# A two-block attention kernel: GpSimd's order of work, the order of the first loads, the order of the pipeline's fill, and 28 identity transposes on TensorE at the start

### What does this kernel compute?

```python
def _ln(x, g, b):
    m = jnp.mean(x, axis=-1, keepdims=True)
    v = jnp.mean(jnp.square(x - m), axis=-1, keepdims=True)
    return (x - m) * jax.lax.rsqrt(v + EPS) * g + b

def _attn(x, ctx, wq, wk, wv, wo, bo, heads):
    q, k, v = x @ wq, ctx @ wk, ctx @ wv          # split into heads of 8
    ...
    sim = jnp.einsum('bhid,bhjd->bhij', q, k) * scale
    a = jax.nn.softmax(sim, axis=-1)
    out = jnp.einsum('bhij,bhjd->bhid', a, v)
    ...
    return out @ wo + bo

h1 = _ln(x, n1_g, n1_b)
x = _attn(h1, h1, q1, k1, v1, o1_w, o1_b, heads) + x
h2 = _ln(x, n2_g, n2_b)
x = _attn(h2, context, q2, k2, v2, o2_w, o2_b, heads) + x
h3 = _ln(x, n3_g, n3_b)
proj = h3 @ ff_w1 + ff_b1
a, g = jnp.split(proj, 2, axis=-1)
x = a * jax.nn.gelu(g, approximate=False) @ ff_w2 + ff_b2 + x
```

### What does the change do?

On GpSimd, `midway` comes behind `normalise`, `place_v`, `add_bias` and `deviate` at the stages before i = 12 and stays ahead of them at i = 12 to 15. The first chunk of the self-attention weights is loaded from the queue of SyncE behind the first piece of x and the first vectors, and no longer from ScalarE's queue at the start. On VectorE `low_halves(i + 4)` ends stage i where `low_halves(i + 3)` stood behind the first reduction, and `residual` and two steps of `renormalise` move. ScalarE does `high_halves` ahead of the last exponential. On TensorE `turn_stack` stands ahead of `turn_h` and `project` in the stages of the fill, `project` stands ahead of `scores(i + 1, 2)` in the later ones, and for the first two items part 1 of the stack is turned into another bank, so that it needn't wait for the copy of part 0. TensorE makes 28 transposes of the identity, as soon as the identity is there, into a bank whose content nobody reads.

```diff
--- before.py
+++ after.py
@@ -35,6 +35,7 @@
 FF_TURNS = J - 3
 NORMS_AHEAD = range(J - 4, J + 3)
 AT_ONCE = 2
+AWAKE = 28
 VECTORS = ["L0_xattn_n1_g", "L0_xattn_n1_b", "L0_xattn_n2_g", "L0_xattn_n2_b", "L0_xattn_n3_g", "L0_xattn_n3_b",
            "L0_xattn_o1_b", "L0_xattn_o2_b", "L0_xattn_ff_b2", "L1_xattn_b_out"]
 
@@ -155,6 +156,7 @@
     def sync(sp):
         load_x(sp, 0)
         load_vectors(sp, 0, 2, M.norm1_loaded)
+        M.self_w.load(sp, d, 0)
         load_x(sp, 1)
         M.self_w.load(sp, d, 1)
         load_vectors(sp, 2, len(VECTORS), M.vectors_loaded)
@@ -438,7 +440,7 @@
 
         def order(i, at):
             at(split_max, i)
-            if i < J:
+            if J - LOOKAHEAD <= i < J:
                 midway(i)
             for j in projected(i):
                 if j >= 2:
@@ -446,7 +448,7 @@
             at(place_v, i)
             at(add_bias, i + 4)
             at(deviate, i - 3)
-            if i >= J:
+            if not J - LOOKAHEAD <= i < J:
                 midway(i)
             if i == -2:
                 pool.memset(blocks.qB[:, 1, :, :, :].bitcast(F32), 0.0).then_inc(qB_blank[1], 1)
@@ -482,7 +484,7 @@
             if j >= T_BUFS:
                 act.wait_ge(t_done, 5 * (j - T_BUFS + 1))
             a, b = TURN_PARTS[part]
-            bank = (TURN, TURN, TURN2)[part]
+            bank = (TURN, S[j] if j < 2 else TURN, TURN2)[part]
             act.activation(blocks.turned[:, j % T_BUFS, a:b, :], bank[:, 0:128 * (b - a)].rearrange("p (g n) -> p g n", n=N),
                            ACT.Copy).then_inc(turned_copied, 1)
 
@@ -515,8 +517,8 @@
             at(copy_turned, i + 3, 1)
             at(exps, i - 1, 3)
             at(copy_turned, i + 3, 2)
+            at(high_halves, i + 4)
             at(exps, i - 1, 4)
-            at(high_halves, i + 4)
             midway(i, 0)
             at(copy_aT, i - 2)
 
@@ -599,24 +601,24 @@
 
         def order(i, at):
             at(reduce_max, i, 4)
-            at(low_halves, i + 3)
             at(copy_max, i)
             midway(i, 0)
             at(divide, i - 2)
             at(reduce_max, i + 1, 0)
-            at(residual, i - 3)
             for j in projected(i):
                 at(copy_hT, j)
                 if j == 0:
                     split_weights(0)
             midway(i, 1)
+            at(residual, i - 3)
             at(reduce_max, i + 1, 1)
             at(renormalise, i - 3, 0)
+            at(renormalise, i - 3, 1)
             at(reduce_max, i + 1, 2)
-            at(renormalise, i - 3, 1)
             midway(i, 2)
+            at(renormalise, i - 3, 2)
             at(reduce_max, i + 1, 3)
-            at(renormalise, i - 3, 2)
+            at(low_halves, i + 4)
             if i == 1:
                 split_weights(1)
 
@@ -633,8 +635,8 @@
             if j >= 4:
                 pe.wait_ge(mT_ready, j - 3)
                 pe.wait_ge(turned_copied, 3 * (j - 1))
-            elif j == 3:
-                pe.wait_ge(turned_copied, 3)
+            elif j >= 2:
+                pe.wait_ge(turned_copied, 3 * (j - 1))
             if j >= 1:
                 pe.wait_ge(hT_ready, 2 * j)
             pe.transpose(TURN2[:, 256:384], norm.h[:, u, 0:D0], M.ident[:, :])
@@ -667,13 +669,14 @@
                 if j >= 6:
                     pe.wait_ge(aT_ready, j - 5)
             elif part == 1:
-                pe.wait_ge(turned_copied, 3 * j + 1)
+                if j >= 2:
+                    pe.wait_ge(turned_copied, 3 * j + 1)
             elif j + 1 < J:
-                pe.wait_ge(hT_ready, 2 * (j + 2) if j > 2 else min(6 + 2 * j, 8))
+                pe.wait_ge(hT_ready, 2 * (j + 2))
             else:
                 pe.wait_ge(mT_ready, j - 2)
             a, b = TURN_PARTS[part]
-            bank = (TURN, TURN, TURN2)[part]
+            bank = (TURN, S[j] if j < 2 else TURN, TURN2)[part]
             for n in range(a, b):
                 src, g = (qs, n) if n < GROUPS else (ks, n - GROUPS)
                 last = pe.transpose(bank[:, 128 * (n - a):128 * (n - a) + 128], src[:, 128 * g:128 * g + 128].bitcast(F32),
@@ -757,32 +760,32 @@
             at(scores, i + 1, 0)
             at(scores_turned, i - 1, 2)
             at(project_out, i - 3)
-            early = i < 0
-            if not early:
+            if i >= 0:
                 at(turn_h, i + 4)
             midway(pe, i, 1)
+            at(weighted, i - 1, 0)
             at(scores, i + 1, 1)
             at(scores_turned, i - 1, 3)
-            at(weighted, i - 1, 0)
-            for j in projected(i) if early else ():
-                at(turn_h, j)
+            at(turn_stack, i + 3, 1)
+            at(weighted, i - 1, 1)
+            at(turn_stack, i + 3, 2)
+            for j in projected(i):
+                if i < 0:
+                    at(turn_h, j)
                 at(project, j)
-            at(turn_stack, i + 3, 1)
+            midway(pe, i, 2)
             at(scores, i + 1, 2)
             at(scores_turned, i - 1, 4)
-            at(weighted, i - 1, 1)
-            at(turn_stack, i + 3, 2)
-            midway(pe, i, 2)
             at(weighted, i - 1, 2)
-            if not early:
-                at(project, i + 4)
+            at(turn_a, i - 2)
             at(scores, i + 1, 3)
-            at(turn_a, i - 2)
             at(weighted, i - 1, 3)
             at(scores, i + 1, 4)
             midway(pe, i, 3)
 
         pe.wait_ge(M.placed, 3)
+        for k in range(AWAKE):
+            pe.transpose(PV[:, 128 * (k % 4):128 * (k % 4) + 128], M.ident[:, :], M.ident[:, :])
         stages(order, FIRST, LAST)
 
     P = Programs()
@@ -1673,8 +1676,6 @@
 
         @block.scalar
         def _(act):
-            M.self_w.load(act, d, 0)
-
             def midway(i, point):
                 if point == 0 and i == J + 1:
                     M.load_table(act, ACT.Gelu)
```

### Where does the old version spend its time?

The page is one execution under the profiler, slowest core; times in us unless marked ns, Lnnn a source line. Parts: engine busy times, 40 slices in busy tenths (PEclk is TensorE's granted clock), DMA queues, the critical chain, the costliest instruction groups (busy, mean ns, idle before and its releaser), DMA issues.

```text
span 343.1 us, 7018 instructions; the slowest of 8 cores (338.4 to 343.1 us)
## 1 busy us (share of the span) xinstructions
PE 285.5 (83%) x2240; PEld 196.5 (57%) x2240; DVE 179.3 (52%) x512; ACT 187.1 (55%) x581; POOL 122.7 (36%) x318
## 2 busy tenths in 40 slices
PE   0186588987788778877989888999999999999995
PEld 0144353554454445544545556878877777877673
DVE  3422555556464455555676434323366666665673
ACT  7013446655565346545656743132687777777771
POOL 1772132255633554346445347603221330221100
PEclk9998669999999899999999999999999999999999
DMA  6903554544543234323343000000000000000000
GB/s 113 260 14 76 124 125 85 114 103 97 119 97 69 53 65 78 59 43 63 78 84 69 12 2 0 8 0 2 2 0 2 11 11 2 12 11 2 10 12 20
DMA packets 28004, 18.08 MB, mean 53 GB/s; under 512 B 2912, under 2 KB 26336, under 8 KB 27968
## 3 DMA queue, kind: packets, MB, share of 16 engines
q1 hardware_dynamic: 27824, 17.15, 23.4%
q10 hardware_dynamic: 144, 0.49, 0.6%
HBM read 6.16 MB, written 0.66 MB: 20 GB/s over the span
## 4 chain that ended last, share of the span: by engine, by line
PE 64%; POOL 11%; DVE 5%; SPq 4%; issue 4%; ACT 2%; DMA 2%; POOLq 0%; DVEq 0%; ACTq 0%
PE bank L717 5%; PE bank L679 5%; PE bank L1423 5%; PE bank L690 5%; PE bank L1420 5%; PE bank L1436 4%; PE bank L655 4%; PE bank L1022 3%; PE bank L1473 3%; DVE negmax_a L561 3%; PE bank L706 2%; PE bank L1395 2%; POOL h_a L230 2%; POOL xg_a L225 2%; SPq L356 2%
## 5 line engine op out<-in xcount | busy, mean ns | idle before, releaser
L561 DVE TENSOR_REDUCE negmax_a<-bank 128x4 f32<-128x512 f32 (+1 forms) x80 | 53.5, 671 | 34.6 <-PE bank L690 33.4
L486 ACT ACTIVATE turned_a<-bank 128x512 fp32r<-128x512 f32 (+1 forms) x48 | 25.1, 526 | 60.4 <-PE bank L679 58.5
L494 ACT ACTIVATE pT_a<-bank 128x512 f32<-128x512 f32 (+1 forms) x80 | 47.5, 596 | 12.2 <-PE bank L706 12.1
L1208 ACT ACTIVATE p_l<-bank,negmax_l 128x116 f32<-128x116 f32 (+1 forms) x128 | 44.7, 355 | 7.7 <-DVE negmax_l L1274 6.6
L690 PE MATMUL bank<-kB_a,turned_a 128*128 128x512 f32 x80 | 41.2, 519 | 0.0
L1274 DVE TENSOR_REDUCE negmax_l<-bank 96x2 f32<-96x256 f32 (+1 forms) x64 | 26.3, 410 | 28.4 <-PE bank L1420 15.4
L717 PE MATMUL bank<-pT_a,vpad_a 128*32 128x128 f32 (+1 forms) x640 | 33.7, 288 | 0.0
L706 PE MATMUL bank<-qB_a,turned_a 128*128 128x512 f32 (+1 forms) x80 | 29.9, 406 | 2.0 <-DMA qB_a<-mT_a 2.0
L640 PE MATMUL bank<-ident,h_a 128*128 128x128 f32 x16 | 5.6, 352 | 28.3 <-POOL hs_a L236 28.2
L679 PE MATMUL bank<-ident,qs_a 128*128 128x128 f32 x80 | 16.8, 312 | 11.9 <-DVE ks_a L552 11.6
L717 PEld LDWEIGHTS bank<-pT_a,vpad_a 128*32 128x32 f32 (+1 forms) x640 | 12.9, 108 | 22.7 <-issue 18.9
(11 more groups left out here) (181 smaller groups left out, 681.9 us busy)
## 6 DMA issues: line engine op xcount, KB each, us to landing
kB_a<-turned_a SPq DMA_DIRECT2D x64, 80.0 KB, 2.3
qB_a<-turned_a SPq DMA_DIRECT2D x64, 80.0 KB, 2.2
last_pack_sb<-in_last_pack SPq DMA_DIRECT2D x4, 340.0 KB, 3.9
ff_pack_sb<-in_ff_pack SPq DMA_DIRECT2D x4, 320.0 KB, 3.8
VEC<-in_vectors SPq DMA_DIRECT2D x1, 640.0 KB, 13.5
out<-yt_l SPq DMA_DIRECT2D x8, 80.0 KB, 1.6
qB_a<-mT_a SPq DMA_DIRECT2D x32, 10.0 KB
self_pack_sb<-in_self_pack ACTq DMA_DIRECT2D x1, 480.0 KB, 6.6
```

The costliest lines, as they stand in the source:

```text
L486: act.activation(blocks.turned[:, j % T_BUFS, a:b, :], bank[:, 0:128 * (b - a)].rearrange("p (g n) -> p g n", n=N), ACT.Copy).then_inc(tur ...
L494: act.activation(pT[0:keys(j), n % RING, :], T[n % 2][0:keys(j), :], ACT.Exp, scale=scale).then_inc(p_ready, 1)
L561: dve.tensor_reduce(negmax[:, j % 2, 4 * g:4 * g + 4], src, AX.X, ALU.max, negate=True).then_inc(s_reduced, 1)
L1208: last = act.activation(p[0:rows, u, c, at:at + cols], S[c % 2][0:rows, at:at + cols], ACT.Exp, bias=negmax[0:rows, m:m + 1], accum_out=su ...
```

### What were the times without the change?

| | before |
|---|---|
| time, median of 3 runs | 346.61 us (346.54 to 348.76) |
| profiled execution, its own time | 345.84 us |
| its span, slowest core (cores: 338.4 to 343.1) | 343.1 us |
| TensorE busy (PE) | 285.5 us, 83% |
| TensorE weight loads (PEld) | 196.5 us, 57% |
| ScalarE busy (ACT) | 187.1 us, 55% |
| VectorE busy (DVE) | 179.3 us, 52% |
| GpSimd busy (POOL) | 122.7 us, 36% |
| chain that ended last, by engine | PE 64%, POOL 11%, DVE 5%, SPq 4%, issue 4%, ACT 2%, DMA 2% |

### Did it help?

New time over old: 0.9494, so faster.

The kernel after takes 329.47 us, median of 4 runs (328.8 to 329.95), against 346.58 us for the kernel before in the same comparison. The ratio is 0.9494, with a 95% interval of 0.9449 to 0.9538: 5% faster, 17.1 us. The profiled execution's slowest core spans 327.1 us (343.1 before), and the eight cores 323.4 to 327.1 us. Every median and ratio in this text is of fast runs alone: in some executions a few cores run several us longer at a lower granted clock, as in two of the four with the old order of loads (335.71 and 336.41 us), and these are left out.

A forecast was written before the change was run, and what follows sets the result against it. The prediction took a loop through GpSimd, whose splits ahead of normalise left TensorE idle, to bound the attention stages. It summed 346.6 - 13.6 - 1 - 3 = 329.0 us and took 329.5 us, range 323.5 to 336.5.

The forecast's parts named there:

- TensorE's wait behind the splits: Attention stages 4 to 11: splits moved behind normalise take off nearly the whole TensorE wait, 8 x 1.7 = 13.6 us.
- 1 us at stage 3: Attention stage 3: moving the smaller piece of GpSimd's work gives about 1 us.
- GpSimd has the slack for the moved work: Attention stages: GpSimd keeps slack for the moved splits, being busy only 36% of the span.
- The feared loop: Attention stages: splits behind deviate delay the next split_max and maxima; with later first loads, 349 us; chance of slower 0.02.
- 3 us from the fill: Fill: stacks no longer cut in two, so keys' DMA and item 1's copies start earlier; 3 us over three stages.
- a next wait: Some stages will find another wait once the first is gone, so 329.5 us is taken in place of 329.0.
- 0 us for the 28 transposes: Start: the transposes fit before the first real work; a higher clock may not outlive the gap; 0 us, at best 3.
- 0 us for the loads: Start: loads carry the same bytes and VectorE still finishes all items' statistics ahead of the first hT; 0 us.

### Why was the prediction right, and where its sum was only right by balance?

The main cause of the measured outcome is GpSimd's order: in eight stages of the attention pipeline it worked through the weight splits for the feed-forward part before it normalised the item for which TensorE was waiting. With the splits put behind normalise and nothing else changed, the kernel took 327.15 us against 346.4, ratio 0.944 (0.9416 to 0.9465). With everything else of the change but not that edit it took 353.64 us. So this edit is enough for the whole gain, and without it there is none. The other parts together take about 2 us back on top of it (329.47 against 327.15); that difference is at the edge of the noise (0.9449 to 0.9538 against 0.9416 to 0.9465), and it is the sum of a gain in the fill and a loss in the stages, told below. A stage here runs from one turn_h to the next, turn_h being TensorE's transpose of the item that GpSimd has normalised.

- **TensorE's wait behind the splits, 1.7 us in each of eight stages, 13.6 us in sum.** Right in mechanism and close in size. The stage went from 10.73 to 9.15 us, and the stretch of eight stages from 87.2 to 73.1 us, 14.1 us less; 1.4 us of that is one stage of before that ran at a mean granted clock of 0.86, so the new order gave 12.7 us. The step took the wait as nearly all gone, and with the GpSimd edit alone it is: TensorE never waits for normalise there, the stage is 8.87 us, and the same stretch takes 71.0 us, 16.2 us less: 1.85 us a stage, and 1.4 us for the stage of before at a lower clock. In the whole change 0.27 us a stage is left, and 0.23 us for the split of the maxima.
- **1 us at stage 3, where a smaller piece of GpSimd's other work moved too.** 0.9 us by the traces (10.18 to 9.28 us).
- **GpSimd has the slack for the moved work.** Right, though the reason given, a busy share of 36% over the span, says little of these stages, in which GpSimd was busy 5.2 of 9.15 us. The split began 3.25 us behind turn_h and was over before the next maxima (GpSimd was idle 1.62 us ahead of them). The feared loop, splits that delay the next maxima, did not appear.
- **3 us from the fill, since the keys' DMA starts earlier.** The trace bears the mechanism out: that DMA was issued at 24.60 us in place of 27.88. The turn_h of stage 0, the first behind the fill, came 3.9 us earlier, but the two stages behind it took 1.5 us more, so 2.4 us were left; about half a microsecond of that 1.5 goes back to the term that comes next (stage 1 took 9.73 us, and 9.27 with that move undone). With the GpSimd edit and only the new start (loads, transposes, and TensorE's order in the fill), the kernel took 325.17 us against 327.15 for the edit alone. That is 2 us with overlapping intervals, and 3.3 us in the mean span of all cores (322.7 to 319.4). The order in the fill was not run by itself; that the gain is its own is inferred, since neither the loads nor the transposes showed an effect clear of noise.
- **The term that was missing.** The new place of VectorE's low_halves, ahead of the last reduction of the maxima, puts 0.55 us of work into the loop from scores through the maxima, GpSimd's split and its normalise, to turn_h. That costs 0.24 to 0.28 us in each of the stages 2 to 10 and 0.46 us in stage 1, 3.2 us from the turn_h of stage 0 to that of stage 11. It is about half of the 0.55 us moved, because without it TensorE waits 0.4 us a stage for ks_a, the low part of the keys, which low_halves itself writes. With this one move undone the kernel took 324.95 us, ratio 0.9367 (0.9311 to 0.9423), against 329.47, ratio 0.9494. I had only left half a microsecond for "a next wait", where this move cost 4.5 us; the wait was there, and the diff put it there. So the forecast of 329.5 us met 329.47 by luck: the GpSimd edit gave 19.3 us where 13.6 + 1 were counted, the new start about 2 where 3 were counted, and the move of low_halves took about 4.5 where 0.5 was left, 16.8 us in sum against 17.1 forecast and 17.1 measured.
- **0 us for the 28 transposes.** Right: without them the kernel took 328.92 us, at the same ratio of 0.9494. They raised the clock for the next transpose on five of eight cores (0.27 us, 0.42 at the lower clock), and after 6.85 us of idle time the first projection was back at the low level (1.97 us for two matmuls; 1.07 at the high one). By the Trainium skill, "TensorE: Matmul & The Clock Gate", section "What's actually happening", the low clock is the default and activity releases it, and an idle stretch brings it back. The trace agrees: 0.27 us behind the transposes, and the low clock again behind the idle time.
- **0 us for the loads.** Nothing against it is shown, and about 1 us stays open. The first piece of x was there at 3.5 us and not at 7.7, and that was worth nothing by itself, because VectorE took the statistics of the other six items (12.78 us) ahead of the first copy of hT, the turned item that the projection reads: 14.70 us after, 14.60 before. With the old order of loads put back the kernel took 330.28 us, median of 2 runs, ratio 0.953 (0.9494 to 0.9566), which overlaps the 0.9494 (0.9449 to 0.9538) of the kernel after. The first projection began at a median of 15.7 us over the 40 cores profiled with the new order of loads, and of 15.8 over the 24 with the old. By the Trainium skill, "DMA: Bandwidth & Descriptors", section "Issuing engines are not separate DMA queues", loads issued by ScalarE and SyncE share the same 16 DMA engines and interleave. The traces agree on the first piece: with the weights issued by ScalarE at the same moment its statistics began at 5.2 to 7.7 us, and with the weights behind it on the same queue at 3.5 to 3.9.

Why the rest without the GpSimd edit is slower than the kernel before (353.64 us against 346.4) is shown in part. At full clock its stage is 10.9 to 11.0 us, against 10.73, a difference of the size that the move of low_halves has in the kernel after; it was not undone here by itself. The larger part is the granted clock: on its slowest core five of the seven stages looked at ran at a mean of 0.75 to 0.86 and took 1.5 to 2.8 us more, and over the eight cores 29 of 56 such stages, against 12 of 56 in the kernel before. Why the clock fell there more often wasn't shown. TensorE's waits in a stage hardly tell the two kernels apart (2.3 and 2.2 us in sum, the longest 2.1 and 1.7). In the same stages of the kernels with the GpSimd edit, where the waits sum to 0.3 to 0.5 us, none of the stages ran at a lower clock on any core.

### What carries over to other kernels?

In a pipeline in which each engine runs a fixed program, put first what another engine waits for and last what is needed only later: here that order on one engine with a busy share of 36% was worth 19 us of 346. Then follow the loop that remains through every engine, since work put ahead of one of its links can cost up to its full length in each stage: the splits (1.86 us) cost 1.85 us a stage, and the 0.55 us of VectorE's work about half of its length, as another wait stood right behind it. Take such moves one at a time, as half of a good bundle can hide what the other half gives. Waking TensorE's clock was of no use here, where 6.85 us of idle time still lay between the wake-up and the first projection.

### What did the runs show of the hardware that was not expected?

The granted clock of TensorE also fell in the midst of dense work. In the kernel before, the same stage with the same instructions took 10.73 us at a mean granted clock of 1.00 and 12.12 at 0.86; with the GpSimd edit taken out of the change it took 10.9 to 11.0 us at 1.00, 12.5 at 0.86 and 13.76 at 0.75. Inside such a stage one pair of matmuls took 1.13 us in the chain of waits where it takes 0.57, so stretches of the stage ran at the half level, 1.2 GHz, and not at something in between. By the Trainium skill, "TensorE: Matmul & The Clock Gate", section "A second HAM failure mode: psum-queue depth-cycling", short idle times between groups of matmuls can make the clock swing between its two levels. The counts here fit that in part: in stages 4 to 10, over all eight cores, 29 of 56 stages dipped where the waits summed to 2.3 us, 12 of 56 where they summed to 2.2, and none where they summed to 0.5 or less. But a dip also came in stage 2 at waits of 0.5 us, on one core of the kernel without the identity transposes (10.74 us at 0.84) and on one core of that with the old order of loads (10.72 at 0.84), and no run isolated the cause. In the kernel after one such dip lies behind the attention part, between 184 and 193 us, at a mean clock of 0.81. Five of its eight cores have it and took 185.0 to 185.7 us from the last turn_h to the end, the three without it 184.1 to 184.2. Such a dip thus accounts for about 1.2 of the 1.4 us that this part took more than before.
